# Later turns of gathered rows, later weight loads and later dense products in a recommendation tower

### What is the reference?

```
e = stack([tbl_f[ids[:, f]] for f in range(26)], axis=1)    # 2048 x 26 x 128
sd = einsum('bfd,bd->bf', e, x)                             # x: 2048 x 128
ss = einsum('bfd,bgd->bfg', e, e)
z = concatenate([x, sd, ss[:, iu, ju]], axis=1)             # iu, ju = triu_indices(26, k=1)
h = concatenate([z, x], axis=1)                             # 607 columns
h = maximum(h @ W_top1 + b_top1, 0)                         # 607 x 512
h = maximum(h @ W_top2 + b_top2, 0)                         # 512 x 256
y = h @ W_top3                                              # 256 x 1
```

### What was edited?

Turn steps among the picks go from seven to five. Before, the order after the third pick step was turn 2, pick, turns 3 and 4, pick, turn 5, pick, turn 6; now it is turn 2, pick, turn 3, pick, turn 4, pick. Turn steps 5 and 6 are done among the grams of chunks 4 and 5. The weight pieces are reordered, with the pair weights first, and wait for gathers 27, 29, 31, 31, and so on instead of 14, 16, 18, ... 30. The sum of the two dense weights and the first two dense products stand behind the grams of the seventh chunk.

```diff
-TURNS_AFTER = (0, 2, 1, 2, 1, 1)
+TURNS_AFTER = (0, 2, 1, 1, 1, 0)
...
-PIECE_GATHERS = 2
+FIRST_PIECE_GATHER = 27
...
-        pieces = [(wd[:, i, :], w_dense[:, i, :], dense_loaded) for i in range(2)]
-        pieces += [(wp[:, t, :], w_pairs[:, t, :], weights_loaded) for t in range(kt_n)]
+        pieces = [(wp[:, t, :], w_pairs[:, t, :], weights_loaded) for t in range(kt_n)]
+        pieces += [(wd[:, i, :], w_dense[:, i, :], dense_loaded) for i in range(2)]
         pieces += [(w2s[:, m, :], w2[:, m, :], weights_loaded) for m in range(m1)]
...
             for i, (to, of, loaded) in enumerate(pieces):
 
-                sp.wait_ge(gathered[len(plan) - PIECE_GATHERS * (len(pieces) - i)], 16)
+                sp.wait_ge(gathered[min(len(plan) - 1, FIRST_PIECE_GATHER + 2 * i)], 16)
                 sp.dma_start(to, of).then_inc(loaded, 16)
...
-            pe.wait_ge(wds_ready, 1)
-            pe.wait_ge(x_loaded, 16)
-            dense(0, 0)
-            dense(0, 1)
             for c in range(chunks):
                 grams(c)
+                if c == chunks - 2:
+                    pe.wait_ge(wds_ready, 1)
+                    pe.wait_ge(x_loaded, 16)
+                    dense(0, 0)
+                    dense(0, 1)
...
-            dve.wait_ge(dense_loaded, 32)
-            nc.vector.tensor_tensor(wd[:, 0, :], wd[:, 0, :], wd[:, 1, :], ALU.add).then_inc(wds_ready, 1)
             for e in dve_empties:
                 empty(dve, nc.vector.tensor_copy, early[e]).then_inc(emptied_dve, 1)
             for c in range(chunks):
                 for u in range(c * chunk_units, (c + 1) * chunk_units):
                     copy_gram(dve, nc.vector.tensor_copy, u, (2, 3)).then_inc(gram_dve, 1)
+                if c == chunks - 2:
+                    dve.wait_ge(dense_loaded, 32)
+                    nc.vector.tensor_tensor(wd[:, 0, :], wd[:, 0, :], wd[:, 1, :], ALU.add).then_inc(wds_ready, 1)
```

### What does the profiler show before the change?

One profiled execution on the slowest core, in us unless ns is written; L12 is line 12 of the kernel. 1 busy time (PEld: TensorE's weight loads), 2 busy tenths in 40 slices (PEclk: granted clock), 3 DMA queues, 4 the chain that ended last, 5 costly groups with the idle time before them and its releaser, 6 DMA issues.

```text
span 84.3 us, 1276 instructions; the slowest of 8 cores (80.0 to 84.3 us)
## 1 busy us (share of the span) xinstructions
PE 77.0 (91%) x454; PEld 68.5 (81%) x454; DVE 34.8 (41%) x92; ACT 30.1 (36%) x61; POOL 38.0 (45%) x73
## 2 busy tenths in 40 slices
PE   1989999999999999999993399999999979999981
PEld 1867788888888888888882387899999969998960
DVE  1689996495297000000001100238878735212131
ACT  4590000500291053002932220177878867111110
POOL 4588888878767847777044275850000000000000
PEclk9999999999999999999999965999999999999999
DMA  0999317476685786668498332432213116520000
GB/s 20 195 301 257 119 31 266 86 263 134 222 191 211 221 180 193 196 136 293 116 272 216 120 99 64 93 93 93 60 43 101 57 34 153 105 40 0 0 0 0
DMA packets 9044, 11.11 MB, mean 132 GB/s; under 512 B 5636, under 2 KB 6639, under 8 KB 9038
## 3 DMA queue, kind: packets, MB, share of 16 engines
q1 hardware_dynamic: 7870, 8.91, 34.8%
q0 software_dynamic: 1024, 2.10, 13.6%
q10 hardware_dynamic: 144, 0.03, 0.2%
HBM read 10.17 MB, written 0.87 MB: 131 GB/s over the span
## 4 chain that ended last, share of the span: by engine, by line
PE 39%; DMA 28%; POOL 22%; issue 7%; ACT 2%; DVE 0%
DMA rows<-gather_table,idx 25%; POOL rows L406 17%; PE gram_ps L481 16%; PE gram_ps L446 7%; POOL made L403 5%; PE layer_ps L497 5%; PE gram_ps L506 4%; DMA ids_in<-gather_ids 2%; PE layer_ps L491 2%; PE turn_ps L497 2%; PE gram_ps L515 1%; ACT turned L622 1%; ACT gram L603 1%; PE turn_ps L491 1%; PE turn_ps L457 1%
## 5 line engine op out<-in xcount | busy, mean ns | idle before, releaser
L406 POOL DMA_INDIRECT rows<-gather_table,idx x32 | 31.1, 972 | 8.7 <-POOL made L403 8.7
L446 PE MATMUL turn_ps<-one_hot,staged 128*128 128x256 f32 x104 | 25.7, 413 | 0.3 <-DMA staged<-tbl 0.3
L446 PEld LDWEIGHTS turn_ps<-one_hot,staged 128*128 128x128 f32 x104 | 21.6, 210 | 4.0 <-DMA staged<-tbl 0.6
L706 DVE TENSOR_SCALAR one_hot<-id_rows,row_of 128x512 f32<-128x512 f32 x44 | 17.8, 484 | 5.1 <-PE turn_ps L446 4.5
L446 PE MATMUL gram_ps<-one_hot,staged 128*128 128x256 f32 x72 | 17.8, 408 | 0.0
L446 PEld LDWEIGHTS gram_ps<-one_hot,staged 128*128 128x128 f32 x72 | 14.6, 206 | 2.3
L622 ACT COPY turned<-turn_ps 128x512 f32<-128x512 f32 (+2 forms) x7 | 6.2, 938 | 28.0 <-PE turn_ps L446 22.4
L481 PE MATMUL gram_ps<-turned 128*123 128x108 f32 x128 | 14.4, 272 | 0.6 <-ACT turned L622 0.6
L481 PEld LDWEIGHTS gram_ps<-turned 128*123 128x123 f32 x128 | 14.0, 188 | 0.9 <-ACT turned L622 0.7
L603 DVE COPY gram<-gram_ps 27x108 f32<-27x108 f32 x32 | 11.2, 349 | 5.0 <-PE gram_ps L481 3.4
L603 ACT COPY gram<-gram_ps 27x108 f32<-27x108 f32 x32 | 11.0, 344 | 3.4 <-PE gram_ps L481 3.0
(11 more groups left out here) (40 smaller groups left out, 31.9 us busy)
## 6 DMA issues: line engine op xcount, KB each, us to landing
staged<-tbl SPq DMA_DIRECT2D x6, 512.0 KB, 4.2
staged<-tbl SPq DMA_DIRECT2D x4, 640.0 KB, 4.4
wp<-w_pairs SPq DMA_DIRECT2D x3, 234.0 KB
rows<-gather_table,idx POOLq DMA_INDIRECT x32, 4.1
wd<-w_dense SPq DMA_DIRECT2D x2, 256.0 KB, 6.6
w2s<-w SPq DMA_DIRECT2D x4, 128.0 KB
gram_scratch<-gram SPq DMA_DIRECT2D x2, 169.0 KB
gram_scratch<-gram SPq DMA_DIRECT2D x1, 253.5 KB
```

Of the source, the lines that this page charges most:

```text
L406: nc.gpsimd.indirect_dma_start(rows[:, g, :], None, gather_table, bass.IndirectOffsetOnAxis(idx[:, g:g + 1], 0),).then_inc(gathered[g], 16)
L446: last = nc.tensor.matmul(ps[:, at * samples:(at + 1) * samples], staged[j % STAGES][0:pick_rows[j], t, :], one_hot(k)[0:pick_rows[j], t, ...
L706: last = nc.vector.tensor_scalar(one_hot(k)[0:tall, t], id_rows[0:tall, j0:j0 + count, :], row_of[tiles][0:tall, t:t + 1], None, ALU.is_equal)
```

### What were the times without the change?

| what | value |
|---|---|
| time, median of 3 runs | 85.44 us (85.06 to 86.47) |
| the profiled execution's own time | 86.08 us |
| span of its slowest core (core 0) | 84.3 us |
| spans of the 8 cores | 80.0 to 84.3 us |
| busy on core 0: TensorE, VectorE, ScalarE, GpSimd | 77.0, 34.8, 30.1, 38.0 us |
| mean granted TensorE clock, core 0 | 0.980 |
| granted clock on core 0 from 36 to 48 us, 48 to 54 us, 54 to 84 us | 1.00, 0.72, 1.00 |
| issue to landing of a gather: least, median, most | 2.5, 4.1, 8.5 us |
| issue to landing of a dense weight piece, median | 6.6 us |

### What did the forecast say?

TensorE bounds but for one hole: 5.2 us saved, 2.9 left after added gram work, then a stop 4 us longer than counted makes 1.1 lost; clock and earlier gather offset. Forecast 86.5 us, range 84.0 to 88.9.

### Faster or slower?

New time over old: 1.087, so slower.

The changed kernel is slower by 8.7%: 92.84 us in the median (92.38 to 102.82, four runs) against 85.95 us for the kernel before (85.06 to 86.84), a ratio of 1.087 with a 95% interval of 1.077 to 1.098.

What follows compares the result with a forecast made beforehand.

Steps and rivals of the forecast that it cites:

- The gain ahead of the grams: Ahead of the grams: last pick follows its neighbour, ends at 49.2, grams start near 49.8 instead of 54.98, 5.2 us saved.
- the hole that was read off one core: Ahead of the last pick: TensorE waits 2.60 us for gather 23, then the pick takes 6.24 instead of 4.48 us.
- The chain that stops TensorE: Among the grams: gather 31 lands near 55, first store issues about 58.2, unit 8's copies wait, TensorE stops 59.0 to 63.5.
- the landing of the store: Sync queue: first gram store, behind 1.26 MB, takes at most 3.5 us to landing, near 62.
- the clock: After TensorE's stop in the grams: a lower granted clock can take another us, as after the present hole.
- an earlier last gather: At the gathers: the last one coming sooner can return one us, against the us taken by a lower clock.
- a loss of 1.1: Whole change: grams ending 2.9 us ahead, less a TensorE stop 4 us more than counted, become about 1.1 us lost.
- short waits for turns: Among the grams: TensorE waits about 0.5 us after each of two more turn steps until ScalarE has emptied them.
- The dense products: In the gram stage: the moved dense products add 0.45 us.
- The two more turn steps in the gram stage: Among the grams: each adds 0.45 us and about 0.5 us until ScalarE has emptied it.

### Why was the prediction wrong?

The main cause of the slowdown is the place of the first gram store in the sync engine's program, behind seven weight pieces that now wait for the last gather. The store left about 4 us after its data was ready and then took 6.2 us to land behind 1.26 MB of weights. The copies that overwrite the stored gram waited 2.8 to 7.3 us for it, and TensorE stood still for 3.5 to 7.7 us on every core, then ran at half clock for some 4 to 7 us. With the first two stores issued between the pieces and nothing else changed, no core waited more than 0.42 us for a store, and the ratio to the kernel before fell from 1.087 to 1.025.

The forecast was 86.5 us with an upper bound of 88.9; the time was 92.84. Point by point:

- The gain ahead of the grams was right for the slowest core and too large for the rest. The forecast had the last pick end at 49.2 and the grams start near 49.8, 5.2 us sooner; on the slowest core they started at 49.17, 5.8 us sooner than on the slowest core before. Over the cores the median gain was 3.9 us, because the hole that was read off one core was not on all: one core before had none, and on four of the eight the last pick took 4.48 or 4.55 us, not 6.24. The reason given, the later turns, was half of it: with the later weights and the turns back among the picks the grams also started at 50.7 in the median, and with the later turns and the old weights at 50.1, so either part removes the hole.
- The chain that stops TensorE was named rightly: last gather landed at 54.48 (forecast 55), store issued at 57.68 (58.2), stop from 58.4 (59.0).
- The step that failed on the slowest core is the landing of the store, "with at most 3.5 us to landing", near 62. That bound came from the kernel before, whose store had nothing ahead of it. It was used in the same sentence that put 1.26 MB ahead. It measured 6.17 us from the second issue to the landing on the slowest core; with those pieces cut to 64 columns the store was used 2.9 to 3.5 us after its first issue, with the full ones 3.9 to 6.6. TensorE resumed at 66.1, not 63.5, and the stop was 7.70 us where 4.5 was forecast.
- The step that failed on all cores is the clock. The forecast allowed "another us" for it and let an earlier last gather return one, so that it stood in the sum at nothing. Its own rows gave more: behind the hole of 2.60 us the last pick took 6.24 instead of 4.48 us. Three units and a turn step at half clock cost 2.7 us on the slowest core, with a granted clock of 0.57 from 66 to 72 us. On the other seven the stop was 3.5 to 5.6 us, 4.6 in the median of them and so near the forecast, and still their spans were 87.4 to 90.3 us. An estimate of the clock's cost there, what is left of the stage after 15.21 - 0.56 us, TensorE's waits and 1.32 us for turns and dense products, is 2.0 to 3.3 us, more than any of them lost to a longer stop.
- On the slowest core the sum went wrong by 5.5 us: a loss of 1.1 was forecast and the spans differ by 6.6. The stop makes 3.2 of that, the clock 2.7 and the wait of the next point 1.3; 0.6 more was gained ahead of the grams, and 1.1 us of short waits for turns, which the forecast counted by themselves, did not come on top of the stop.
- A wait was overlooked. The dense products were booked at 0.45 us. VectorE's sum stands behind its copies of the unit just computed, so TensorE waited 1.31 us for it on all cores; with the first two stores between the pieces and the sum ahead of these copies the wait was gone, and the ratio to the kernel before fell from 1.025 to 1.005.
- The two more turn steps in the gram stage were sized at 0.45 + 0.5 us each. With the stores out of the way, the shortest stage was 18.85 us with them late and 16.41 with them early, 1.2 us each.

What stays open: in some executions a core began its grams or the first unit's copies 1 to 4 us late without a DMA wait that the profile names. With the first two stores between the weight pieces, core 7 finished its last pick at 48.84 and started the grams 2.95 us later instead of 0.88, as VectorE's copy began at 50.94; the granted clock then stood at 0.50 from 52 to 54 us, and that core was the slowest of its execution. This carries part of the 2.5% left in that kernel, and was not tried by itself. Open too is why, with the same order of issues and the turns back among the picks, the second store landed 5.7 and 5.8 us after its issue on two cores and within 3.3 to 4.3 us on the others.

### What carries over to other kernels?

A queue issued from one engine is one line: before a load is made to wait for something late, look for everything that stands behind it, above all stores that free a buffer. Take the landing time of a transfer from a row in which as much traffic stands ahead of it as in the new order. When you forecast that TensorE stops, put the half clock behind the stop into the sum, with a size from a row. When work starts sooner, the waits that it used to arrive after come due: here, with the old order of loads, the store left at 55 to 59 us, which harmed nobody as long as the grams started late.

### What did the runs show of the hardware?

- Half clock is paid for after the stop, in full work: every core of the changed kernel, stopped for 3.5 to 7.7 us, did its next unit in 1.98 or 1.99 us instead of 1.01. The Trainium skill, "TensorE: Matmul & The Clock Gate", section "What's actually happening", gives the two levels as 1.2 and 2.4 GHz. The ratio of these rows, 1.97, agrees. Shorter stops were enough as well. With the seven weight pieces ahead of the store cut to 64 columns, a stop of 2.61 us on core 1 was followed by a unit of 1.93 us and full speed again some 4 us later, one of 2.73 us on core 6 by a unit of 1.99 us and two more at 3.49 instead of 1.87 us. In the kernel before, a hole of 2.60 us did it. The length of the stop alone does not tell what follows: with the pieces so cut, core 5 stopped for 1.88 us and kept a clock of 1.00, while core 7 stopped for 1.73 us and had 0.50 from 63 to 66 us.
- The sync queue took 0.31 to 0.46 us to issue a weight piece, whether it was whole or 64 columns wide: seven pieces kept it from 54.5 to 57.6 us.
